# Placing an encoder's values for the sums over keys on GpSimd in place of ScalarE

### What is the reference?

```python
smask = _sierpinski_mask(Sx)            # 1 where (i & j) == 0, else 0
def layer(h, p):
    q = (h @ wq + bq_).reshape(Bx, Sx, H, HD).transpose(0, 2, 1, 3)
    k = (h @ wk + bk_).reshape(Bx, Sx, H, HD).transpose(0, 2, 1, 3)
    v = (h @ wv + bv_).reshape(Bx, Sx, H, HD).transpose(0, 2, 1, 3)
    scores = jnp.einsum('bhqd,bhkd->bhqk', q, k) * scale
    scores = scores * smask
    a = jax.nn.softmax(scores, axis=-1)
    att = jnp.einsum('bhqk,bhkd->bhqd', a, v)
    att = att.transpose(0, 2, 1, 3).reshape(Bx, Sx, Dx) @ wo + bo_
    h = _ln(h + att, g1, be1)
    ff = jax.nn.gelu(h @ w1 + b1_, approximate=False) @ w2 + b2_
    h = _ln(h + ff, g2, be2)
    return (h, None)
```

### Which lines change?

In the encoder the jobs `v0` and `v1` leave ScalarE's table, and GpSimd makes the eight copies of a half itself, ahead of its sums, each behind the one before. It waits first for the products of the half two before, which read the same part of `VD`. The semaphore now counts eight placings to a half, and TensorE and VectorE wait for eight. The part of each batch in `VD` gets its own 14 spare columns, so that a load of 32 columns at the end of one batch's part no longer reaches into the other's. The dense attention keeps its copies on ScalarE.

```diff
+        self.placings = 4 * CB if sparse else CB
...
-          (-26, "qk11"), (-108, "gs1"), (-108, "gs2"), (-107, "gs3"), (-25, "v0"), (-106, "gh0"),
+          (-26, "qk11"), (-108, "gs1"), (-108, "gs2"), (-107, "gs3"), (-106, "gh0"),
...
-          (-8, "v1"), (80, "oev1")],
+          (80, "oev1")],
...
-        VD = sb("VD", [P, B * NK * VT + 32 - PW])
+        VD = sb("VD", [P, B * (NK * VT + 32 - PW)])
...
-        VDv = VD[:, 0:B * NK * VT].rearrange("p (b k r w) -> p b k r w", b=B, k=NK, w=PW)
+        VDv = VD[:, :].rearrange("p (b c) -> p b c", b=B)[:, :, 0:NK * VT]\
+            .rearrange("p b (k r w) -> p b k r w", k=NK, w=PW)
...
-                            h.wait(pe, a.v_placed, CB, CB)
+                            h.wait(pe, a.v_placed, a.placings, a.placings)
...
-                            col = ((h.b * NK + kt) * (H // 2) + NJ * (k // 2) + j) * PW
+                            col = h.b * (NK * VT + 32 - PW) + (kt * (H // 2) + NJ * (k // 2) + j) * PW
...
-                    (half + -1).wait(v, a.v_placed, CB, CB)
+                    (half + -1).wait(v, a.v_placed, a.placings, a.placings)
...
+        def pool_place(g, half):
+
+            a = A1
+            if half.off < B:
+                g.wait_ge(A0.o_evac, UNITS * (half.off + 1))
+            else:
+                (half + -B).wait(g, a.o_evac, UNITS, UNITS)
+            for x in range(CB):
+                half.wait(g, a.v_evac, x + 1, CB)
+                for i in range(4):
+                    p, ab = divmod(i, 2)
+                    src = VN[KT * p:KT * (p + 1), TC * x:TC * (x + 1), :]\
+                        .rearrange("p t (r a d) -> p t r a d", a=2, d=HD)
+                    half.wait(g, a.v_placed, 4 * x + i, a.placings)
+                    g.tensor_copy(VDv[KT * ab:KT * (ab + 1), half.b, 2 * TC * x + p:2 * TC * (x + 1):2, :,
+                                      VW * ab:VW * ab + HD], src[:, :, :, ab, :]).then_inc(a.v_placed, 1)
+            half.wait(g, a.v_placed, a.placings, a.placings)
+
...
         def pool_half(g, half):
             a = A1
             if a.alive(half):
+                pool_place(g, half)
                 pool_sums(g, half)
```

### What did one profiled run look like?

The page is one execution under the profiler, slowest core; times in us unless marked ns, Lnnn a source line. Parts: engine busy times, 40 slices in busy tenths (PEclk is TensorE's granted clock), DMA queues, the critical chain, the costliest instruction groups (busy, mean ns, idle before and its releaser), DMA issues.

```text
span 1904.8 us, 66373 instructions
## 1 busy us (share of the span) xinstructions
PE 1619.4 (85%) x28545; PEld 906.3 (48%) x28545; DVE 1426.7 (75%) x3359; ACT 1194.1 (63%) x2142; POOL 258.6 (14%) x239
## 2 busy tenths in 40 slices
PE   2999998899957688898989898898988888888986
PEld 1233333233324355555556565555565655555553
DVE  6888888987678767676777868686777776777845
ACT  2157776677832566766766766766666767776742
POOL 2000000000010202030302112121202020302011
PEclk7579999999976799998999999999999999999998
DMA  8022102001032533325242432333333433252000
GB/s 170 6 52 81 40 2 52 2 3 27 1 86 51 136 76 74 92 59 139 54 120 56 121 81 83 80 112 71 99 70 91 111 75 88 57 145 54 7 7 17
DMA packets 153753, 130.78 MB, mean 69 GB/s; under 512 B 65029, under 2 KB 149445, under 8 KB 151445
## 3 DMA queue, kind: packets, MB, share of 16 engines
q1 hardware_dynamic: 136181, 125.75, 27.1%
q10 hardware_dynamic: 17280, 0.79, 0.5%
HBM read 79.25 MB, written 45.88 MB: 66 GB/s over the span
## 4 chain that ended last, share of the span: by engine, by line
PE 39%; DVE 11%; ACT 9%; issue 7%; ACTq 1%; DMA 0%; POOL 0%; SPq 0%; DVEq 0%
PE pB L677 8%; PE pO L692 7%; PE pA L657 6%; PE pG L626 5%; PE pG L636 5%; ACT PB L802 4%; DVE mx L946 3%; DVE bst L477 1%; PE pG L577 1%; PE pG L570 1%; PE pG L512 1%; ACTq L1053 1%; ACT VD L760 1%; ACT HT L715 1%; PE pA L1192 1%
## 5 line engine op out<-in xcount | busy, mean ns | idle before, releaser
L802 ACT ACTIVATE PB<-pB 128x512 f32<-128x512 f32 (+1 forms) x1496 | 831.8, 594 | 407.1 <-PE pB L677 374.6
L946 DVE TENSOR_REDUCE mx<-pA 128x1 f32<-128x512 f32 (+3 forms) x1000 | 642.2, 670 | 198.6 <-PE pA L657 196.0
L677 PE MATMUL pB<-QS,KS 85*32 85x256 bf16 (+3 forms) x11264 | 608.9, 287 | 85.3 <-ACT PB L802 71.0
L657 PE MATMUL pA<-KS,QS 82*32 82x256 bf16 (+2 forms) x8384 | 544.6, 315 | 84.5 <-DVE mx L946 35.8
L692 PE MATMUL pO<-PB,VD 128*32 128x128 f32 (+3 forms) x5632 | 465.9, 404 | 10.3 <-issue 7.3
L677 PEld LDWEIGHTS pB<-QS,KS 85*32 85x32 bf16 x11264 | 257.5, 98 | 380.8 <-ACT PB L802 258.9
L657 PEld LDWEIGHTS pA<-KS,QS 82*32 82x32 bf16 x8384 | 214.6, 100 | 292.0 <-DVE mx L946 116.8
L946 DVE TENSOR_REDUCE mxb<-pA 128x1 f32<-128x512 f32 x304 | 206.6, 680 | 10.3 <-PE pA L657 10.2
L500 POOL TENSOR_TENSOR rstd<-vareps,mhalf 128x4 f32<-128x4 f32 x68 | 69.8, 1027 | 1024.8 <-DVE vareps L486 1023.8
L692 PEld LDWEIGHTS pO<-PB,VD 128*32 128x32 f32 x5632 | 164.8, 113 | 44.7 <-issue 12.9
L626 PE MATMUL pG<-HT,wL 128*128 128x512 f32 x192 | 98.3, 638 | 33.3 <-ACT HT L715 31.0
(11 more groups left out here) (188 smaller groups left out, 1499.9 us busy)
## 6 DMA issues: line engine op xcount, KB each, us to landing
scq<-PQ SPq DMA_DIRECT2D x84, 384.0 KB, 3.4
QS<-scq SPq DMA_DIRECT2D x56, 576.0 KB
KS<-sck SPq DMA_DIRECT2D x84, 384.0 KB
sck<-PK SPq DMA_DIRECT2D x28, 384.0 KB, 5.0
wL<-in_wL SPq DMA_DIRECT2D x6, 576.0 KB, 5.1
QS<-mt SPq DMA_DIRECT2D x168, 8.0 KB, 2.1
rE<-in_rE SPq DMA_DIRECT2D x7, 256.0 KB, 11.2
emr<-sce SPq DMA_DIRECT2D x96, 4.0 KB, 1.7
```

The lines of the kernel that those rows point to most:

```text
L657: ins = pe.matmul(pA[QT * hd:QT * (hd + 1), a.a_bank(half, n), at:at + width], QS[0:R_A, r // NR, head, r % NR * QT:(r % NR + 1) * QT], ro ...
L677: ins = pe.matmul(pB[32 * i:32 * (i + 1), a.b_bank(h, v), at:at + width], KS[0:R_B, head, k0:k0 + 32], allowed(QS[0:R_B, x, head, :], 3, k ...
L802: act.activation(PB[:, pos_, 0:st.cols], pB[:, a.b_bank(h, v), 0:st.cols], ACT.Exp).then_inc(a.b_exped, 1)
L946: v.tensor_reduce(dst[:, gs[0]:gs[-1] + 1, tl[0]:tl[-1] + 1:step], pA[:, a.a_bank(half, n), 0:len(gs) * len(tl) * st.width] .rearrange("p ...
```

### How long did it take before?

| | before |
|---|---|
| time of the profiled execution | 1906.62 us |
| its span | 1904.8 us |
| mean granted TensorE clock, share of full | 0.931 |
| TensorE matmul busy | 1619.4 us (85%) |
| VectorE busy | 1426.7 us (75%) |
| ScalarE busy | 1194.1 us (63%) |
| GpSimd busy | 258.6 us (14%) |
| ScalarE's copies into `VD` (L760) | 112 (96 in the encoder), 48.6 us |
| chain that ended last, TensorE / VectorE / ScalarE | 39% / 11% / 9% |
| of it, the copies into `VD` | 1% |

### What was expected?

TensorE, busy 85% of the span, was taken as the bound, with its waits for stalled engines deciding the rest. Saving 2.1 us a half over eleven halves, 23 us, gave 1883 us, range 1868 to 1900.

### Did it help?

Faster: a run takes 1.6% less time than it did.

The changed kernel took 1880.16 us (median of 4 runs, 1868.49 to 1884.04) against 1909.53 us for the kernel before (4 runs). The ratio is 0.9842, with a 95% interval of 0.9802 to 0.9882: about 30 us faster, between 23 and 38.

A forecast was written before the change was run, and what follows sets the result against it.

The forecast's parts named there:

- The cause: Encoder halves: four ScalarE copies, 1.78 us in one block, twice between exponentials; TensorE runs dry 1.41 and 2.01 us.
- a gain of 2.1 us a half over eleven halves: Encoder halves after the first: figure taken between the two bounds, 23 us in all.
- 1.73 us by the chain that ended last: Encoder halves: copies hold 0.87 us of the first block and 0.86 us of the second, 19 us in all.
- 3.4 us by TensorE's stalls: Encoder halves: TensorE's waits for exponentials behind the two copy blocks, 38 us over eleven halves.
- What is given back: Part of the gain by TensorE's waits goes back to VectorE's maxima and queued exponentials, next in line; no separate size.
- How the two blocks share it: By the chain, copies hold 0.87 us of a half's first block and 0.86 us of its second.
- ScalarE's wait of 0.50 us for the values: Second block of a half: waiting for VectorE to write the values also held the exponentials, 0.50 us.
- ScalarE's 42 us of work: Twelve encoder halves: 24 blocks, 96 copies, leave ScalarE, 42 us of its work.
- GpSimd's side: Before each half's sums GpSimd idles 47 to 72 us; eight copies take 3 to 5 us and fit.
- The way to the other side: GpSimd's copies slow VectorE reductions or evictions, 2 us a half beyond stalls saved: about 1925 us; slower by over 1%: 0.07.

### Why was the prediction right?

**The cause.** TensorE has two banks for the scores that ScalarE turns into exponentials. Twice in each encoder half ScalarE put a block of four copies between two exponentials, and TensorE ran dry behind it, for 1.41 us and 2.01 us. With the copies on GpSimd its waits for exponentials in ten halves fell from 55.7 to 22.5 us, and the kernel from 1909.5 to 1880.2 us, as the prediction had it: the gain is what the copies delayed. With GpSimd still placing the values, and copies of constants of the same length as the old block put on ScalarE behind the same wait, those waits were back at 57.2 us, both stalls at their old length, and the ratio to the kernel before at 0.9962 instead of 0.9842. That is about three quarters of the gain.

**The size: right, in part by a choice.** The prediction said a gain of 2.1 us a half over eleven halves. It had two bounds, 1.73 us by the chain that ended last and 3.4 us by TensorE's stalls, and picked the figure between them; it was not worked out. The net change of the waits is 2.2 us a half, and undisturbed halves are 2.3 us shorter (97.8 to 95.5 us), 25 us over eleven. The measured 30 us have an interval of 23 to 38 us, with the forecast gain of 23 us at its lower end. What the halves leave over is the handover told below, 2.5 us, the granted clock, or noise.

**The granted clock: a term that the prediction did not have.** Over the timed runs the mean granted clock was 0.939 with the change and 0.928 to 0.930 in the kernel before. In 54 runs of the kernel before, 0.01 more of granted clock went with about 13 us less. By that line, an estimate, the kernel before would take 1897 us at a clock of 0.939, and the changed kernel's mean of 1878 us is 19 us below it. So some 11 us of the 30 came together with the higher clock. The split is rough, for the undisturbed halves, which compare both kernels at a granted clock of 1.00, give 25 us. Whether fewer stalls raised the clock stays open.

**What is given back: right in kind.** VectorE's maxima were named as next in line. They took back 1.10 us a half, all of it at the first block. The other thing named, exponentials that had queued up, took nothing that shows: over ten halves the two stalls were 32.9 us, and the waits for exponentials fell by 33.2 us.

**How the two blocks share it: not seen.** The chain showed 0.87 us for one and 0.86 us for the other, and the prediction gave no sign that they differ. They do. With the second block alone moved TensorE's waits for exponentials and maxima in ten halves fell by 18 us and the kernel's ratio was 0.992 (about 15 us faster); with the first alone, by 3 us and 0.9985 (nothing measurable). The waits add up to nearly the 22 us of the whole change. The times add up to 18 us of the 30, and their intervals are too wide to say whether the other 12 us are more than noise. Behind the first block VectorE was nearly as late as ScalarE, so a stall of 1.41 us became one of 1.10 us. Behind the second, nothing else was late, and its 2.01 us vanished. The sum came out right although it did not know this: too much for one block was set off by too little for the other.

**Part of the second stall is a wait, not work.** The prediction said that ScalarE's wait of 0.50 us for the values held the exponentials too. The stalls bear it out. With a full block of constants and no wait the second stall was 1.42 us in most halves and the ratio 0.9915; with the wait they were 2.03 us and 0.9962. The intervals of the two ratios overlap, so what the wait costs in time is not settled by them.

**ScalarE's 42 us of work: not the measure.** The prediction gave that figure but did not add it up, rightly. With all the copies kept on ScalarE, and moved to a place where TensorE was busy with the feed-forward, the kernel was still faster than before (ratio 0.9934).

**GpSimd's side: right, with one detail off.** Eight copies were to take 3 to 5 us; they took 3.7 us, in two blocks of 1.85 us, and 4.66 us in the first encoder half, where all eight ran in a row. They were expected to begin near 1089 us on the clock of the old trace, with both blocks together. In fact the first four run at once when their values are written, some 18 us before the others. In the first encoder half all eight ended at 625.8 us and the first product that needs them began at 630.0 us.

**The way to the other side came, but small.** GpSimd's copies were feared to slow VectorE's reductions or evictions by 2 us a half more than the stalls saved. (The prediction wrote 1925 us for that; its own sum, 1906 and 22, is 1928.) The reductions took the same before and after (busy time, mean ns of one, idle before), as the groups of before and after show, and so did the evictions of the values, 0.68 us each:

```profile
L946 DVE TENSOR_REDUCE mx<-pA 128x1 f32<-128x512 f32 x544 | 360.1, 682 | 151.3 <-PE pA L657 150.2
```
```profile
L948 DVE TENSOR_REDUCE mx<-pA 128x1 f32<-128x512 f32 x544 | 360.4, 683 | 152.7 <-PE pA L659 151.8
...
L1000 POOL COPY VD<-VN 64x256 f32<-64x256 f32 x96 | 40.6, 423 | 208.0 <-DVE VN L838 189.1
```

The Trainium skill, "SBUF — State Buffer", section "Who interferes with whom", says that a reduction on VectorE never contends with GpSimd on this chip; the trace agrees.

Another job of VectorE was slowed: a subtraction on the queries of a half to come (`x<-x,PQ`). It runs beside the first block of GpSimd's copies (1046.07 to 1047.91 us in the changed kernel). Before, then after (timeline):

```profile
1069.74 0.69 DVE L822 TENSOR_TENSOR x<-x,PQ 128x512 f32<-128x512 f32 x1 [0.26 <-ACT PQ L781]
```
```profile
1047.52 0.91 DVE L824 TENSOR_TENSOR x<-x,PQ 128x512 f32<-128x512 f32 x1 [0.26 <-ACT PQ L783]
```

It is followed without a gap by the work up to the maxima for which TensorE then waits 1.10 us. In the four other runs in which GpSimd placed the first block this group took 21.0 or 21.1 us in all, as with the change; before, and in the two runs in which GpSimd did not, it took 18.9 us. In the first encoder half, where the subtraction took 0.69 us with the change too, TensorE's wait was 0.89 us, and with all the copies on ScalarE, but at another place, it was 0.88 us in each half. So about 0.22 us of the 1.10 us a half is GpSimd's doing, a tenth of what the change gains.

### What carries over to other kernels?

A job in a tight producer and consumer pair costs what it delays, not what it takes: look for the stall right behind it, and add the wait that it sits in. Before its price is booked, ask which engine would have been late next at that very place. Here two equal blocks, equal in the chain as well, were worth 0.3 and 1.8 us a half by TensorE's waits. And a stand-in for a cost must first be seen in the trace to have the length of what it stands for: a first block of constants here held the exponentials for 1.23 us in place of 1.81 us and seemed to refute the cause.

### What did the runs show that was not expected?

**VectorE's normalisations can be held for a whole instruction of GpSimd, and the change moved one such meeting.** Once, where the encoder begins, VectorE normalises eight tiles while GpSimd works beside it. Before (timeline):

```profile
621.63 5.81 DVE L493 TENSOR_SCALAR N<-X,mv,rstd 128x128 f32<-128x128 f32 x8
621.80 1.03 POOL L500 TENSOR_TENSOR rstd<-vareps,mhalf 128x4 f32<-128x4 f32 x1 [0.38 <-DVE vareps L486]
622.80 1.26 POOL L992 TENSOR_TENSOR VU<-VN 128x512 f32<-128x512 f32 x1
...
624.70 2.66 POOL L997 TENSOR_TENSOR VU<-VU 128x512 f32<-128x512 f32 x2
...
629.41 0.62 PE L657 MATMUL pA<-KS,QS 82*32 82x256 bf16 x8 [9.81 <-DVE mx L946]
```

After:

```profile
619.97 3.07 DVE L495 TENSOR_SCALAR N<-X,mv,rstd 128x128 f32<-128x128 f32 x8
...
621.13 4.66 POOL L1000 COPY VD<-VN 64x256 f32<-64x256 f32 x8
...
625.21 0.62 PE L659 MATMUL pA<-KS,QS 82*32 82x256 bf16 x8 [7.27 <-DVE mx L948]
```

The eight took 5.81 us beside GpSimd's sums and 3.07 us beside its short copies, which now come first and push the sums behind the normalisation. The first four of before took 0.34 us each; those that met the sums took up to 1.45 us, about as long as one of GpSimd's instructions. TensorE's wait behind them was 9.81 us before and 7.27 us after. It was 7.28 us also when GpSimd placed the values and ScalarE kept a full block of constants and the wait for the values, so this is 2.5 us of the gain that comes from GpSimd's new work and not from ScalarE's relief. The Trainium skill, "SBUF — State Buffer", section "Who interferes with whom", says that in the modes that use two ports, which a `tensor_scalar` like this normalisation can enter, VectorE shares a pair of ports with GpSimd under an exclusive lock, held for the whole instruction by whoever issued first. The 1.28 us of a normalisation that began just behind a sum of 1.26 us agrees. GpSimd's power of 1.03 us on 128x4 does not: beside it the first four kept their 0.34 us. So here not every instruction of GpSimd holds VectorE up, and the measurement decides.

**Copies of one size on ScalarE can differ.** Four copies of 64x256 values in a row held the next exponential for 1.81 us when they moved `VN` into `VD`, and for 1.23 us when they copied a constant into a plain bf16 tile. Which of the differences (the strided target, its type, the partitions, the source) makes this was not tried.

**The granted clock differs from kernel to kernel, roughly with the stalls.** TensorE's waits for exponentials and maxima in ten halves (of one trace each), the ratio, and the mean granted clock over the timed runs:

| | waits, us | ratio | clock |
|---|---|---|---|
| kernel before | 69.4 | 1 | 0.928 to 0.930 |
| full block of constants, behind the wait | 70.9 | 0.9962 | 0.929 |
| only the first block to GpSimd | 66.0 | 0.9985 | 0.928 |
| full block of constants | 61.0 | 0.9915 | 0.935 |
| only the second block to GpSimd | 51.4 | 0.992 | 0.933 |
| short block of constants | 50.4 | 0.9886 | 0.937 |
| copies on ScalarE, at another place | 49.8 | 0.9934 | 0.937 |
| the change | 47.2 | 0.9842 | 0.939 |

The kernels with the most stalls have the lowest clock, on one chip too (31 runs of the kernel before at 0.930, ten each at 0.928 and 0.937 for the first block to GpSimd and for the copies at another place). So the clock goes with the kernel and is not only noise between runs. What in the kernel sets it was not tried.
